# Transformer stack in a software pipeline: an order of their own for the first two turns, layers beside the heads in the light banks, inputs ahead of weights and long fills

### What is the reference?

```python
x = L0(ctx, x)   # layernorms, softmax attention with one head, small MLP (4 hidden), self attention, skip
x = L1(x, ctx)   # linear attention: phi = elu; (Q_phi @ (K_phi.T @ V)) / (Q_phi . sum K_phi); layernorm
x = L2(x, ctx)   # self attention (16 heads), cross attention (16 heads), mixture of 8 experts, top 2
x = L3(x, ctx)   # causal self attention (16 heads), cross attention (16 heads), feed-forward 512
```

### Which lines change?

The engines get a second set of strings, used in the turns that have an `r.n` and no `r.b`, that is the first two. In the turn that has `r.n` and `r.f` and no `r.b`, the second, the layers use the light banks X in the place of O and Z, and the heads no longer wait for them. The loads are split: `cols`, `fc1_w`, `fc1_b` and `fc2_aug` are issued ahead of `rows` and `mats` and have a semaphore of their own. The fills of the wide values, the probabilities and the keys' padding ("blanks") are made by GpSimd after the roots of the first inputs. VectorE handles the first inputs ahead of the row constants.

```diff
+    "early PE": "hhllhlhlhxhhlhhhhhhlxhhlhhhhhlhhhxhhhhlhhhhhhhhxxlhxhhhlhhhllhhhhlhhhllhhllllhhhhxhhlhhlhhhhhhhxhh"
...
+    "early ACT": "hhhlhxhlhhhlhlhhhhlhxxhhhhhxhlhhhlhhhhxhlllhhhlhhxhhhhhhhlhlhhhlllhhhllhhhhlhhhxhhlhhhhhlhhhhihhhh"
...
+ORDER = {turn: in_turn(turns) for turn, turns in TURNS.items()}
...
+def turn_of(r, engine):
+    return f"early {engine}" if not r.b and r.n else engine
...
-        loads = [(cols[:], a["cols"]), (fc1_w[:], a["fc1_w"]), (rows[:], a["rows"]), (mats[:], a["mats"]),
-                 (fc1_b[:], a["fc1_b"]), (fc2_aug[:], a["fc2_aug"])]
+        first_loads = [(cols[:], a["cols"]), (fc1_w[:], a["fc1_w"]), (fc1_b[:], a["fc1_b"]), (fc2_aug[:], a["fc2_aug"])]
+        loads = [(rows[:], a["rows"]), (mats[:], a["mats"])]
...
-        fills += [(x.v_wide[:], 0.0) for x in att] + [(p[:], 0.0) for p in probs]
-        fills += [(att[m].k_wide[:, TILES * GROUP * C:], 0.0) for m in (CROSS2, CROSS3)]
+        blanks = [(x.v_wide[:], 0.0) for x in att] + [(p[:], 0.0) for p in probs]
+        blanks += [(att[m].k_wide[:, TILES * GROUP * C:], 0.0) for m in (CROSS2, CROSS3)]
...
+        def beside_heads(r):
+            return bool(r.n and r.f and not r.b)
+
+        def layer_banks(r):
+            return X if beside_heads(r) else (O, Z)
...
GpSimd:
-            pool.wait_ge(s_weights, weights_in)
-            pool.wait_ge(s_const, 6)
-            alone(inputs(Group(0)))
+            for phase in inputs(Group(0)):
+                if phase == "ctx_elu":
+                    for ap, value in blanks:
+                        pool.memset(ap, value).then_inc(s_blank, 1)
+                    pool.wait_ge(s_blank, len(blanks))
+                    for ap in ones:
+                        pool.memset(ap, 1.0).then_inc(s_blank, 1)
...
ScalarE:
-            act.wait_ge(s_weights, weights_in)
             act.wait_ge(s_fill, filled)
             alone(inputs(Group(0)))
+            act.wait_ge(s_first, first_in)
...
VectorE:
+            alone(inputs(Group(0)))
+            dve.wait_ge(s_fill, filled)
+            dve.wait_ge(s_first, first_in)
             dve.wait_ge(s_weights, weights_in)
-            dve.wait_ge(s_fill, filled)
             r = {n: rows[:, i, :] for i, n in enumerate(ROWS)}
...
             dve.wait_ge(s_const, 6)
-            alone(inputs(Group(0)))
...
TensorE:
                 yield "ctx_turn"
-                if not g.first:
+                if beside_heads(r):
+                    pe.wait_ge(S["low"], at(r.projections[None], "low"))
+                    pe.wait_ge(S["proj_sb"], at(r.projections[None], "proj_sb"))
+                elif not g.first:
...
-                turn(O, lambda b: ctx_hat[:, b, :], C).then_inc(S["turn_ctx"], 1)
-                turn(Z, lambda b: ctx_tok[:, b, 0:D], C).then_inc(S["turn_raw"], 1)
+                turn(L[0], lambda b: ctx_hat[:, b, :], C).then_inc(S["turn_ctx"], 1)
+                turn(L[1], lambda b: ctx_tok[:, b, 0:D], C).then_inc(S["turn_raw"], 1)
...
-                if r.n:
+                if r.n and not beside_heads(r):
                     o_free = z_free = ("l1_steps", r.n, 1)
...
-            pe.wait_ge(s_weights, weights_in)
+            pe.wait_ge(s_first, first_in)
             pe.wait_ge(s_fill, filled)
```

More of the change, by code:

```diff
@@ L134 @@
           "hhhhhhhhhhhhhhhhhhhhhhhhhhhhhhhxxxxxxxxx",
+    "early PE": "hhllhlhlhxhhlhhhhhhlxhhlhhhhhlhhhxhhhhlhhhhhhhhxxlxhhhlhhhllhhhhlhhhllhhllllhhhhxhlhhlhhhhhhhxhh"
+          "ihhxhhhhhhxxhhxhxxxxhxxhhhxhhhxhhhxhhhhhhxhhhhhihhhhhhhhhhxhhhhhhxhhhhhhhhxhhhhihhhhhhhhxxhhxhhi"
+          "hxhhhhhihhxhhhhhihhhhxhxxhxxhhxxxxxxxxhh",
+    "early ACT": "hhhlhxhlhhhlhlhhhhlhxxhhhhhxhlhhhlhhhhxhlllhhhlhhxhhhhhhhhlhlhhhlllhhhllhhhhlhhhxhhhhhlhhhhihhhh"
+          "hlxhhhhhhhlxihhhhhhxxxxxxxhxhhxhhhhxxhxhhhhhhhhhxhhhhhhhhhhhhhxhhhhhiihhhhhhhhxxhhhhhhhhxxhhhxhi"
+          "hxxhhhhxhxxhxxhhxhxhxxxxhxhihhxhhhhhhhhh",
+    "early DVE": "lllhhhxhhlhhhhlhhhhlhhhhhhxhlhhhhhlhlhlxhhxxxhhhhhhhhhlhhllhhhlhhlhlhlllhlxhhhhlhhhhlhhxhhhhhxhh"
+          "hhhxhhhhxhihhxxxxxhhxxhhhhhihhxxhhhxhhhhhxhhhhhhhhhhhhhhhhhhxhhhhhhihhhihhhhxhhhhhhhihhhhhhhxhhh"
+          "hhhihhxxhhxhhxxhhhhhxhxxhxxxxhxxxxhxxhhh",
+    "early POOL": "hhlllhlhhhhlhhhhhhxlhhhhhhhhlhhhhhhhhhhhhhhllllllxlllhhlhhxhhlhhhhhhhhlhhxxhhxhlhhhlhhhhhxhhlhhx"
+          "hhxhhhihhxxhhhxhhhxxxxhxhxhhihhxxhhhhhhhhhhhhhhhxhhhhhhhhhihhhhhhhhxhhxxhxhihhhhxxhhxhhxxhhhhixh"
+          "hxhhhhhhhxhxxhxxxhxxxhhxhxhhhhhhhhhhhihh",
+    "early SP": "hhhhhhhhhxhhhhhhhhhhhlhhhhhxhhhhhlhhlxhlhhhxxllhhhhlhhxhhhhhlhlhlhlllhhhhxhhhlhllhhhxllllhlhhxhh"
+          "lihhhhxhhhxhhhxxxxxhxxhhhhxxhihhhxhhhhhhxhhhxxhhhhhxhhhhhhhhhhihihhxxhhxhhhxxhhhhxhhhhxxhxhhhhhh"
+          "hxxxhixhhxxxhhxhhhxhhhihhhhhhhhhhhhhhhhh",
 }
@@ L140, in in_turn, with weave @@
     return [next(upcoming[turn]) for turn in turns]
[L143 to L161, removed]
+ORDER = {turn: in_turn(turns) for turn, turns in TURNS.items()}
+def turn_of(r, engine):
+    return f"early {engine}" if not r.b and r.n else engine
+def weave(turn, *streams):
     upcoming = [next(s, None) for s in streams]
-    for phase in ORDER[engine]:
+    for phase in ORDER[turn]:
         for i, s in enumerate(streams):
@@ L208, in build @@
         S = {n: ctx.enter_context(nc.semaphore(n)) for n in PER}
+        s_first = ctx.enter_context(nc.semaphore("first_weights_in"))
         s_weights = ctx.enter_context(nc.semaphore("weights_in"))
@@ L211, in build @@
         s_fill = ctx.enter_context(nc.semaphore("filled"))
+        s_blank = ctx.enter_context(nc.semaphore("blanked"))
         s_held = ctx.enter_context(nc.semaphore("held"))
@@ L423, in build @@
                         (ffn_w1[:], a["ffn_w1"]), (ffn_w2[:], a["ffn_w2"])]
+        first_in = 16 * len(first_loads)
         weights_in = 16 * len(loads)
@@ L428, in build @@
                  (ln_eps[:], LN_EPS), (minus_half[:], -0.5), (k_nat[:, 3, :], MAX_SCALE), (q_nat[:, 3, :], 0.0)]
-        fills += [(x.v_wide[:], 0.0) for x in att] + [(p[:], 0.0) for p in probs]
-        fills += [(att[m].k_wide[:, TILES * GROUP * C:], 0.0) for m in (CROSS2, CROSS3)]
+        blanks = [(x.v_wide[:], 0.0) for x in att] + [(p[:], 0.0) for p in probs]
+        blanks += [(att[m].k_wide[:, TILES * GROUP * C:], 0.0) for m in (CROSS2, CROSS3)]
         ones = [x.v[0:nk, :, k::2, COUPLE + k] for x, nk in zip(att, KEYS) for k in range(2)]
-        filled = len(fills) + 4 + len(ones)
+        filled = len(fills) + 4
+        blanked = len(blanks) + len(ones)
         block = ctx.enter_context(nc.Block())
@@ L440, in seq_tok, with wide, wide_parts @@
             return slice(b * T, (b + 1) * T)
[L442 to L446, removed]
+        def beside_heads(r):
+            return bool(r.n and r.f and not r.b)
+        def layer_banks(r):
+            return X if beside_heads(r) else (O, Z)
+        def wide(banks, b):
+            return banks[b // 3][:, (D + 1) * (b % 3):(D + 1) * (b % 3 + 1)]
+        def wide_parts(banks):
+            return [(slice(0, 3), banks[0][:, 0:3 * (D + 1)].rearrange("p (b e) -> p b e", b=3)),
+                    (slice(3, 4), banks[1][:, 0:D + 1].rearrange("p (b e) -> p b e", b=1))]
         def by_seq(ap):
@@ L457, in _ @@
             sp.dma_start(x_tok[:], a["x"][0].rearrange("b t d -> t b d")).then_inc(S["x_in"], 16)
+            for dst, src in first_loads:
+                sp.dma_start(dst, src).then_inc(s_first, 16)
             for dst, src in loads:
@@ L510, in go @@
             def go(r):
-                weave("SP", heavy(r), light(r), *([layers(r.n)] if r.n else []))
+                weave(turn_of(r, "SP"), heavy(r), light(r), *([layers(r.n)] if r.n else []))
             sp.sem_inc(S["out_stored"], START["out_stored"])
@@ L528, in _ @@
             pool.wait_ge(s_fill, len(fills))
-            for ap in ones:
-                pool.memset(ap, 1.0).then_inc(s_fill, 1)
             for m in (ident, ident_bf):
@@ L552, in inputs @@
                 yield "ctx_elu"
+                if g.first:
+                    pool.wait_ge(s_weights, weights_in)
+                    pool.wait_ge(s_const, 6)
                 pool.wait_ge(S["ln_x"], at(g, "ln_x"))
@@ L651, in go @@
             def go(r):
-                weave("POOL", light(r), *([layers(r.n)] if r.n else []), *([inputs(r.i)] if r.i else []))
-            pool.wait_ge(s_weights, weights_in)
-            pool.wait_ge(s_const, 6)
-            alone(inputs(Group(0)))
+                weave(turn_of(r, "POOL"), light(r), *([layers(r.n)] if r.n else []), *([inputs(r.i)] if r.i else []))
+            for phase in inputs(Group(0)):
[5 more added lines that the diff above has]
+                        pool.memset(ap, 1.0).then_inc(s_blank, 1)
             for r in BEFORE:
@@ L674, in inputs, with layers @@
                 act.activation(ctx_phi[:], ctx_phi[:], ACT.Exp).then_inc(S["ctx_exp"], 1)
-            def layers(g):
+            def layers(r):
+                g, L = r.n, layer_banks(r)
                 yield "ctx_turn"
```

(75 more changed lines are left out.)

20 lines of the change are left out of this document (10 added, 10 removed).

### What did one profiled run look like?

The page is one execution under the profiler, slowest core; times in us unless marked ns, Lnnn a source line. Parts: engine busy times, 40 slices in busy tenths (PEclk is TensorE's granted clock), DMA queues, the critical chain, the costliest instruction groups (busy, mean ns, idle before and its releaser), DMA issues. The chain is left out here.

```text
span 2805.6 us, 69952 instructions
## 1 busy us (share of the span) xinstructions
PE 2378.3 (85%) x27712; PEld 1659.8 (59%) x27712; DVE 1531.1 (55%) x4449; ACT 1520.5 (54%) x2379; POOL 551.7 (20%) x730
## 2 busy tenths in 40 slices
PE   3656989898989989897989989898989989888975
PEld 2334647575666757575666657575766657564643
DVE  3343555657465565657465665656465565635232
ACT  1324555665656565665656655665666565645432
POOL 2111112121212122122212222121212122111111
PEclk9655989999999999999999999999999999998975
DMA  2100010101010110101010110111010111110000
GB/s 113 34 16 13 23 29 19 33 23 45 24 44 24 29 29 24 33 24 44 23 44 24 31 31 21 31 26 42 23 44 24 33 29 24 28 29 17 17 20 17
DMA packets 103753, 84.22 MB, mean 30 GB/s; under 512 B 15001, under 2 KB 102682, under 8 KB 102938
## 3 DMA queue, kind: packets, MB, share of 16 engines
q1 hardware_dynamic: 103449, 79.91, 11.6%
HBM read 14.21 MB, written 4.19 MB: 7 GB/s over the span
## 5 line engine op out<-in xcount | busy, mean ns | idle before, releaser
L992 DVE TENSOR_REDUCE smax<-by_query_banks 128x8 f32<-128x616 f32 (+1 forms) x512 | 516.3, 1008 | 351.0 <-PE by_query_banks L1309 350.4
L778 ACT ACTIVATE probs<-by_key_banks 77x1024 f32<-77x1024 f32 (+1 forms) x480 | 485.5, 1011 | 165.9 <-PE by_key_banks L1332 162.6
L1246 PEld LDWEIGHTS by_key_banks<-moe_w,hid 128*128 128x128 f32 x4096 | 476.0, 192 | 14.1
L1246 PE MATMUL by_key_banks<-moe_w,hid 128*128 128x128 f32 x4096 | 483.7, 275 | 0.0
L759 ACT ACTIVATE hid<-by_query_banks,cols 128x512 f32<-128x512 f32 x512 | 334.7, 687 | 268.5 <-PE by_query_banks L1237 266.7
L1380 PE MATMUL weighed_bank<-probs,values 128*32 128x128 f32 x8192 | 361.6, 299 | 4.9 <-ACT o_sb L783 2.7
L1309 PE MATMUL by_query_banks<-k_int,q_int 32*128 32x128 f16 (+1 forms) x4096 | 199.8, 220 | 168.8 <-DVE smax L992 87.3
L1309 PEld LDWEIGHTS by_query_banks<-k_int,q_int 32*128 32x128 f16 x4096 | 121.6, 99 | 335.7 <-issue 219.6
L1380 PEld LDWEIGHTS weighed_bank<-probs,values 128*32 128x32 f32 x8192 | 209.1, 116 | 97.6 <-issue 46.3
L772 ACT ACTIVATE m_sb<-turned_bank 16x128 f16<-16x128 f32 x256 | 67.9, 265 | 297.5 <-PE turned_bank L1362 297.4
L1332 PE MATMUL by_key_banks<-q_int,k_int 32*128 32x128 f16 x3840 | 208.8, 232 | 9.2 <-ACT probs L778 7.0
(11 more groups left out here) (238 smaller groups left out, 3915.1 us busy)
## 6 DMA issues: line engine op xcount, KB each, us to landing
q_int<-q_nat SPq DMA_DIRECT2D x256, 128.0 KB, 2.7
k_int<-k_nat SPq DMA_DIRECT2D x128, 128.0 KB, 2.7
k_int<-k_nat SPq DMA_DIRECT2D x128, 77.0 KB, 2.3
x_tok<-in_x SPq DMA_DIRECT2D x17, 256.0 KB, 3.1
q_int<-m_sb SPq DMA_DIRECT2D x256, 4.0 KB
out<-res SPq DMA_DIRECT2D x16, 256.0 KB, 2.7
ctx_tok<-in_ctx SPq DMA_DIRECT2D x17, 154.0 KB
hid<-in_moe_w SPq DMA_DIRECT2D x1, 2048.0 KB
```

The costliest lines, as they stand in the source:

```text
L778: act.activation(probs[h % 2][0:nk], pair[0:nk], ACT.Exp, scale=DH ** -0.5)\
L992: dve.tensor_reduce(smax[h // 2 % 2][:, pair, :], scores, AX.X, ALU.max, negate=True)\
L1246: last = pe.matmul(B[e % 2][:, seq_tok(b)], hidden[e % 2][:, c, seq_tok(b)], moe_w2[:, e, c, :], start=(c == 0), stop=(c == CHUNKS - 1))
```

### How long did it take before?

| what | us |
|---|---|
| median of 3 runs (2804.61 to 2808.42) | 2806.71 |
| the profiled execution | 2807.83 |
| its span | 2805.6 |
| TensorE (PE) busy | 2378.3 (85%) |
| VectorE (DVE) busy | 1531.1 (55%) |
| ScalarE (ACT) busy | 1520.5 (54%) |
| GpSimd (POOL) busy | 551.7 (20%) |
| TensorE busy in 0 to 150 us | 71.6 |
| TensorE busy in 150 to 250 us | 59.3 |
| TensorE busy in 400 to 570 us | 154.4 |

### Did it help?

Change in run time: -0.84%.

| what | before | after |
|---|---|---|
| median of 4 runs, us | 2807.57 | 2783.49 |
| lowest to highest, us | 2804.61 to 2808.97 | 2780.68 to 2786.38 |
| ratio, 95% interval | | 0.9916 (0.9899 to 0.9933) |
| span of the profiled execution, us | 2805.6 | 2779.5 |
| TensorE busy, us | 2378.3 | 2374.3 |

The kernel became 24.1 us faster, by the medians. Busy times hardly moved: nothing was computed faster, work was moved into idle time.

What follows compares the result with a forecast made beforehand. In the filling, a chain of short dependent operations, not an engine's sum, was taken to set the pace. Gains of 8 + 11.5 + 2.5 = 22 us turn 2806.7 into about 2785 us, range 2772 to 2798.

Steps and rivals of the forecast that it cites:

- only the filling of the pipeline changes: Loop untouched; in the filling a chain of short dependent operations sets the pace, and what is saved shifts everything behind it.
- 20.5 us for the cross heads leaving the path: Second turn, features to first maximum: 34.2 us against 13.7 in the first; cross heads beside the layers leave this path.
- 8 us for the start: Start of the kernel: inputs ahead of weights let VectorE begin near 4.5 us, first transposition near 9.1 instead of 17.36.
- the long fills, which would stand in the way of the root, move behind it: Step within the start's 8 us gain: the long fills go behind the root, so they do not delay it.
- 9 us lost to the interleaving: Second turn's layers: head operations of up to a microsecond stand ahead of chain links, 0.4 us for some 22 phases.
- 2.5 us gained by a fitted order in the first turn: First turn: an order fitted to these turns may shave 2 or 3 us more, entered in the sum as 2.5.
- The sum, 22 us: Whole kernel: 8 for the start, 11.5 net for the cross heads, 2.5 for the fitted order.

### Why was the prediction right, and which terms were not?

The main cause of the 24.1 us: in the second turn the first group's cross attention heads no longer stand between the second group's features and the heads of its self attention. That path, from the features to the first maximum of the self attention, shrank from 34.20 to 14.03 us, 20.2 us. New banks for the layers are not enough: with the layers in the light banks but the old order in that turn it stayed at 33.78 us, and the kernel took 2799.0 us where the one before took 2804.0, no more gain than the new start gives. With the new order and banks but the old start it was 14.74 us, and the kernel took 2788.8 us. The new order without the banks was not run; that it needs them follows from the program alone, since a head would wait for layers that stand behind it on the same engine.

The second cause is the start: with it alone the kernel took 2796.5 us where the one before took 2804.0, and the third turn began 5.0 us earlier. 5.0 for the start and 17.4 for what was added to it make the 22.4 us that the third turn begins earlier. Taken in the other order the shares differ: with banks and order alone the third turn began 13.4 us earlier (14.9 without 1.5 us that the experiment's own load order cost), which leaves 7.5 to 9.0 us to the start; that run had the lower clock told of below.

- The prediction held that only the filling of the pipeline changes, as a chain of short dependent operations that shifts all behind it. Right: of the 24.1 us, 22.4 are there where the third turn begins, and TensorE's busy time in the whole kernel is the same within 4 us.
- It took 20.5 us for the cross heads leaving the path, from the difference of the two turns. Right: 20.2.
- It took 8 us for the start. Too large: 5.6 us at the first features. The first transposition came even earlier than computed, at 8.19 us where 9.1 was forecast (17.36 before). The failed step was "the long fills, which would stand in the way of the root, move behind it": moved behind the root they stood in the way of `x_hat`, whose four operations took 6.77 us instead of 1.12. With GpSimd made to wait for `x_hat` first they took 1.11 us again and the features came at 12.73 instead of 16.30 us, 9.2 us ahead of the 21.88 before: without this term the start would have brought more than the 8 us.
- It took 9 us lost to the interleaving, 0.4 us for each of some 22 phases. Much too large: the layers' stretch of the second turn grew by 0.6 us, with 13.5 us more of TensorE's work and 9.5 us more of ScalarE's in it. Two things are in that 0.6. The heads' operations fell mostly into waits of the chain; and the granted clock of the stretch was 0.61, against 0.52 before. With new banks and order but the old start it was 0.53, and the stretch took 3.4 us more than before and 2.8 us more than in the changed kernel. Of these 2.8 us 2.3 lie in one place, where the same 40 matmuls and the same work of VectorE took 9.23 us at a clock of 0.50, and 6.90 us in the changed kernel at 0.91. So the interleaving cost 3.4 us at most in these runs, and that the changed kernel shows only 0.6 it owes in part to the clock. The new banks may have a share in the cost: with them and the old order, with no heads beside the layers, the stretch took 52.76 us at a clock of 0.50.
- For what comes behind that it had no term, and 1.8 us were lost there: from the first maximum to the last `o_sb` of the second group's self attention it took 25.94 instead of 24.18 us. The first group's router has work in this stretch in both kernels, but its eight matmuls (1.87 us from 200.44 us) now stand ahead of the fourth maximum on TensorE and no longer behind it, and from the third maximum to the fourth it took 6.33 instead of 4.41 us. This was read from the timelines and not tested.
- It took 2.5 us gained by a fitted order in the first turn. Wrong: that stretch was 1.0 us longer than before. Up to the last `o_sb` of the first turn the new strings changed next to nothing (85.36 us from the first features, 85.22 before, 85.08 with the new start and the old strings). The loss lies behind that, in two places. From the last `o_sb` to the next features it took 3.37 us, against 2.98 before, at the same clock (0.99 and 1.00) and with 0.6 us more of VectorE's work in it, so the new order is the likely cause there. With the new start and the old strings the same place took 3.89 us, but at a clock of 0.50, so the clock alone can cost more there than the order did. And the last link to the second turn's first operation took 6.52 us instead of 6.05; with the start alone it was 6.22, and in the five kernels with new strings in the first turn and the light banks in the second 6.5 to 7.2. Which of these two costs it stays open.
- The sum, 22 us, was met within 2.1 us by luck, because wrong terms cancel: 8.4 us too much loss for the interleaving, against 8.0 us too much gain (2.4 for the start, 3.5 for the first turn, 0.3 for the heads, and the 1.8 left out). The remaining 1.7 us between the 22.4 us and the medians' 24.1 lie in the loop, whose length varied by 8 us between the traces.

### What carries over to other kernels?

In the filling of a software pipeline look at each turn for work of one group that stands in the path of another only by a shared buffer: give it other banks there, and an order of its own, since with the banks alone the order kept the heads behind the layers (33.78 us of path against 14.03). Work woven into a chain of dependent operations can cost the chain little where every engine is well under full (here TensorE rose from 22.6 to 36.1 us busy in 52 us, for 0.6 us, or 3.4 us in a run at the lower clock): price it from the waits of the chain and not by a fee for each phase, and look at the granted clock before you read the difference. When work is moved out of one link's way, check what the next links on the neighbouring engine do at that time: the long fills here were no longer ahead of the chain and cost 3.6 us at the first features beside it.

### What did the runs show of the hardware?

A row of fills on GpSimd shuts VectorE's `tensor_scalar` out. Two operations of 128x128 elements that took 0.34 us each elsewhere took 6.07 and 5.88 us, and ended at 14.39 and 14.45 us, when the row of eight fills (8.10 to 14.31 us) had ended; the second may have stood behind the first. With a wait after each fill the longest took 1.20 us, about one fill (1.12 us), and two operations came through at each pause of 0.06 us. The Trainium skill, "SBUF — State Buffer", section "Who interferes with whom", says that VectorE in a two-port mode, which `tensor_scalar` can enter, and GpSimd exclude each other for a whole instruction. The trace agrees that one is shut out rather than slowed, but here it lasted for the whole row of instructions and not for one.

Not all of VectorE's operations were held: beside the fills, `scalar_tensor_tensor` on `ctx_phi` took 0.67 to 0.68 us and the row constants' `tensor_tensor` 0.28 to 0.29 us, as without them. The same section says that an operation with two SBUF inputs contends only with a GpSimd instruction that reads SBUF, which a fill does not; these rows agree. So does the other side of it: in the kernel before, GpSimd's `tensor_tensor` on `skip`, which does read SBUF, began 0.17 us behind that `scalar_tensor_tensor` and took 1.64 us, against 1.26 in the changed kernel, where nothing of the kind ran beside it. And a `tensor_scalar` of 128x4 elements (`shift`, 0.17 us before the change) took 1.25 us beside the same operation on `skip` (1.26 us) where the long fills had been moved behind `x_hat`.
